# A spectral convolution layer: the w half of the inverse transform in eight channels at every second tile, and a later wait for the second half's additions

## The chip, the cores and the metric

One core of one Trainium2 chip runs the kernel. The time is device microseconds (us) of one execution, the median of a few runs. All data is fp32.

## What is computed

The input x is 16 images of 256 x 256 points with 64 channels (NHWC). The reference takes a real 2-D FFT over h and w of each channel, keeps 20 x 20 of the modes, mixes the channels of every kept mode with a complex 64 x 64 matrix, transforms back, and adds a linear layer and the input itself:

```python
fft = jnp.fft.rfftn(points, axes=(1, 2))
idx1 = jnp.concatenate([jnp.arange(H - M1 // 2, H), jnp.arange(0, M1 // 2)])
modes = fft[:, idx1, :M2, :]
modes = jnp.einsum('xyij,bxyj->bxyi', kernel, modes)
spec = jnp.zeros((B, H, Wr, C), dtype=fft.dtype)
spec = spec.at[:, idx1, :M2, :].set(modes)
ifft = jnp.fft.irfftn(spec, s=(H, W), axes=(1, 2))
return ifft + points @ w_lin.T + points
```

Because few modes are kept, every transform is a set of small matrix products with cosine and sine tables.

## The kernel before

There are three stages. **Stage one** (up to about 700 us) loads all 268 MB of x once and transforms it forward. **Stage two** (up to about 755 us) mixes the channels and leaves the spectrum of each image in `spec`. **Stage three** (the rest, and what the change touches) loads x once more, computes the output and stores it.

Stage three works in tiles: 128 rows of h by 32 columns of w by 64 channels, 1 MB in and 1 MB out. An image has TILES = 16 of them, and a pass of the loop over Q (64 passes) does four, t = 0 to 3. Four tiles live in the upper half of `ring`, one slot for each t; a result is written over its input and stored from there. Two tiles of one pair (t = 0, 1, then 2, 3) are the two h halves of the same 32 columns.

For each tile **TensorE** (`quarter`, L519 to L535) does, in this order:
- waits for the tile's load (L522) and for the copy that empties the banks of the last w transform (L523), then `turn_x` (L474) for halves 0, 1 and 2: four transposes each, which turn x so that channels lie on partitions, into banks 0, 1, 2;
- waits until all four additions of the tile before are done (L526, semaphore `added`), until the rows for this pair are there (L527, `now_in`), and for POOL's copies (L528, `copies_in`); then the fourth `turn_x`, into bank 3;
- `inverse_h(t)` (L494): eight matmuls, g = 0 to 3 by two halves, that transform the rows of the current image along h into banks 4 to 7. Matmul g writes bank 4 + g, from array rows 32g;
- waits for ScalarE's four copies of the turned x (L529 to L532), then `inverse_w(t, 0)` (L481): the w transform of four channels of the *next* image, 16 matmuls, into banks 0 and 1;
- `linear(0)` and `linear(1)` (L506): the linear layer, 32 matmuls each, added onto banks 4, 5 and 6, 7.

The other engines in stage three:
- **ScalarE** (`take_x`, L604) copies each turned half from its bank to `xt`.
- **VectorE** (L702 to L708) for each tile first takes the w transform's result out of banks 0 and 1 to `rows_all` (`take_group`, L686), then adds banks 4, 5, 6, 7 to x in the ring, one `add_x` (L693) each; the first two wait for `linear(0)`, the last two for `linear(1)`. Each adds 1 to `added`. A memset at L676 gives `added` a credit of 1, so that the wait at L526 for 4(4Q + t) + 1 means "all four additions of the tile before".
- **POOL** (`inverse`, L323) makes for each pair of tiles the rows that `inverse_h` reads (`rows_of`, L314), and for each tile the two copies of the spectrum that are the stationary side of `inverse_w` (`copy_group`, L303).
- **SyncE** (`inverse`, L259) waits for a tile's four additions, issues its store (L262), waits for the store of the tile before, and issues the load of the tile three ahead into the slot that this frees (L206).

All of these are orders written out by hand; nothing is planned by a scheduler. Before the loop, GROUPS = 16 w transforms (L537 to L540) prepare the first image.

Of the kernel before, what the change touches and what calls it, by code (L numbers as in the profile page):

```python
# [28 lines left out]
F32 = mybir.dt.float32  # L29
ALU = mybir.AluOpType  # L30

P = 128
H = W = 256
C = 64
KX = 20
KP = 11
ROWS = 2 * KP - 1
# [5 lines left out]
UNIT = 512  # L43
UNITS = TILES * TILE // UNIT
SLOTS_3 = 4
GROUPS = TILES
QUARTERS = TILES // 4
UW = UNIT // C
HALF = 64
# [18 lines left out]
def spectral_conv(nc, x, k_re, k_im, w_lin, t_h, t_w, t_id, t_iw, t_ih, out):  # L68
    NB = x.shape[0]
    BH = NB // 2  # L70
    with ExitStack() as ctx:  # L71
# [41 lines left out]
        hcol = spec[:, 16 * W:16 * W + 2 * ROWS * C]  # L113

        xt = sb("xt", [P, 4, UNIT], F32)
        copies = sb("copies", [PAIR, 2, HALF], F32)
        rows_now = sb("rows_now", [P, 2, UNIT], F32)
        credit = sb("credit", [P, 4], F32)

# [80 lines left out]
        def _(sp):  # L200
# [57 lines left out]

            def inverse(b, first, last):  # L259
                for j in range(TILES):  # L260
                    sp.wait_ge(added, b * UNITS + 4 * (j + 1) + 1)
                    sp.dma_start(x_tile(out, b, j), slot(SLOTS - SLOTS_3 + j % SLOTS_3)).then_inc(  # L262
                        stored[j % SLOTS_3], 16)
                    if (first and j == 0) or (last and j + SLOTS_3 - 1 >= TILES):
                        continue
                    before = (j - 1) % SLOTS_3
                    n = TILES // SLOTS_3 * b + (j - 1) // SLOTS_3 + 1
                    sp.wait_ge(stored[before], 16 * n)
                    j2 = j + SLOTS_3 - 1
                    load_again(b if j2 < TILES else b + 1, j2 % TILES)  # L270
# [9 lines left out]
        @block.gpsimd  # L280
        def _(pool):
            pool.memset(w_nat[:], 0.0).then_inc(w_zeroed, 1)
            pool.memset(copies[:], 0.0)
            pool.memset(credit[:, 0:1], 0.0).then_inc(now_used, 3)
            pool.wait_ge(h_done, NB * (TILES // 2))
            pool.memset(yrow, 0.0).then_inc(zeroed, 1)
            pool.wait_ge(modes_in, 2 * NB)

            def stationary(q, buf, at):

                wait(pool, mix_done, q - 1)
                pool.tensor_copy(mstat[buf], modes[:, bass.ds(at * MW, MW)]).then_inc(mstat_in, 1)

            stationary(0, 0, 0)
            stationary(1, 1, KP + 10)
            with pool.Fori(1, 10) as k:
                stationary(2 * k, 0, k)
                stationary(2 * k + 1, 1, k + KP)

            pool.wait_ge(s_act, KP)  # L300
            pool.wait_ge(s_dve, KP - 1)

            def copy_group(n, v, image, odd, after):  # L303

                if not (isinstance(n, int) and n < 2):
                    pool.wait_ge(iw_done, n - 1)
                for r in range(2):
                    src = sub(spec[HALF * odd:HALF * odd + MODES, :], image * (ROWS * C) + 4 * v + 2 * r,
                              [[1, 2], [C, ROWS]])
                    dst = sub(copies[HALF * r:HALF * r + MODES, :, :], v % 2 * HALF, [[CLASS, 2], [1, ROWS]])  # L310
                    pool.wait_ge(*(after if r == 0 else (copies_in, 2 * n + 1)))
                    pool.tensor_copy(dst, src).then_inc(copies_in, 1)  # L312

            def rows_of(m, wq, par):  # L314

                pool.wait_ge(now_used, 2 * m + 1)
                pool.wait_ge(copies_in, 2 * GROUPS + 4 * m)
                pool.nop(nofuse=True)
                src = sub(rows_all[0:ROWSPEC, :], par * WCLASS * C + wq * UW, [[WCLASS, C], [1, UW]])
                dst = sub(rows_now[0:ROWSPEC, :, :], wq % 2 * UNIT, [[UW, C], [1, UW]])  # L320
                pool.tensor_copy(dst, src).then_inc(now_in, 1)  # L321

            def inverse(b, par, image, last=False):  # L323

                pool.wait_ge(b_in, (b + 1) * GROUPS)
                for wq in range(TILES // 2):
                    m = b * (TILES // 2) + wq
                    rows_of(m, wq, par)
                    if last:
                        if wq == 0:  # L330
                            pool.memset(credit[:, 1:2], 0.0).then_inc(copies_in, 2 * GROUPS)
                        continue
                    for v in range(2 * wq, 2 * wq + 2):
                        n = (b + 1) * GROUPS + v
                        copy_group(n, v, image, 1 - par, (now_in, m + 1) if v % 2 == 0 else (copies_in, 2 * n))

            for n in range(GROUPS):
                copy_group(n, n, 0, 0, (copies_in, 2 * n) if n else (mstat_in, 2 * (KP - 1)))
            with pool.Fori(0, BH - 1) as i:
                inverse(2 * i, 0, i)  # L340
                inverse(2 * i + 1, 1, i + 1)
            inverse(NB - 2, 0, BH - 1)
            inverse(NB - 1, 1, None, last=True)


        @block.tensor
        def _(pe):
# [132 lines left out]

            def inverse_w(v, first_bank):  # L481

                for cc in range(2):
                    for g in range(4):
                        for r in range(2):
                            last = pe.matmul(bank[first_bank + r][CLASS * g:CLASS * g + ROWS,  # L486
# [4 lines left out]
                                             tile_position=(HALF * r, CLASS * g))  # L491
                last.then_inc(iw_done, 1)

            def inverse_h(t):  # L494

                hh, par = t % 2, t // 2
                for g in range(4):
                    rows = slice(CLASS * g, CLASS * g + ROWS)
                    for half in range(2):
                        last = pe.matmul(bank[4 + g][half * C:(half + 1) * C, :],  # L500
# [18 lines left out]
            def quarter(Q):  # L519

                for t in range(4):
                    pe.wait_ge(x_in[SLOTS - SLOTS_3 + t], 16 * (Q + 2 * NB + 1))  # L522
                    pe.wait_ge(b_in, 4 * Q + t + GROUPS)  # L523
                    for half in range(3):
                        turn_x(Q, t, half)
                    pe.wait_ge(added, 4 * (4 * Q + t) + 1)  # L526
                    pe.wait_ge(now_in, 2 * Q + t // 2 + 1)  # L527
                    pe.wait_ge(copies_in, 2 * (4 * Q + t + GROUPS + 1))  # L528
                    turn_x(Q, t, 3)  # L529
                    inverse_h(t)  # L530
                    pe.wait_ge(xt_in, 4 * (4 * Q + t) + 4)
                    pe.nop(nofuse=True)  # L532
                    inverse_w(t, 0)
                    linear(0)
                    linear(1)  # L535

# [78 lines left out]
        def _(dve):  # L615
# [57 lines left out]
                    kernels(2 * k + 2, 0)  # L673
                take_spread(k)

            dve.memset(credit[:, 2:3], 0.0).then_inc(added, 1)  # L676
            combine(0)
            kernels(2, 0)
            step(1)
# [6 lines left out]
            def take_group(n, v, odd, first_bank):  # L686

                dve.wait_ge(iw_done, n + 1)
                src = sub(bank[first_bank][0:ROWSPEC, :], 0, [[UNIT, 2], [1, 2 * WCLASS]])
                dst = sub(rows_all[0:ROWSPEC, :], odd * WCLASS * C + v * 4 * WCLASS, [[2 * WCLASS, 2], [1, 2 * WCLASS]])  # L690
                dve.tensor_copy(dst, src).then_inc(b_in, 1)  # L691

            def add_x(Q, t, s, r):  # L693
# [7 lines left out]
                take_group(n, n, 0, n % 2 * 2)  # L701
            with dve.Fori(0, QUARTERS * NB) as Q:  # L702
                for t in range(4):
                    n = 4 * Q + t + GROUPS
                    take_group(n, 4 * (Q % QUARTERS) + t, (Q // QUARTERS + 1) % 2, 0)
                    for s in range(2):
                        for r in range(2):
                            add_x(Q, t, s, r)  # L708
# [49 lines left out]
```

## Time and profile before

| | |
|---|---|
| median of 3 runs | 2293.05 us (2292.6 to 2303.97) |
| the profiled execution's own time | 2296.01 us |
| its span | 2294.2 us |
| TensorE busy / weight loads | 1984.4 us (86%) / 1385.0 us (60%) |
| VectorE, ScalarE, POOL busy | 847.3 us (37%), 778.2 us (34%), 222.3 us (10%) |
| moved by DMA | 819.56 MB, mean 357 GB/s |
| mean granted TensorE clock | 0.96 of full |

The span is the time of the profiled instructions of one execution; that execution's own time is 1.8 us more. Shares of busy time are means over three stages with different limits, so stage three has to be read by itself. TensorE works with several small matmuls at a time in different parts of its array; where the text says "start to start" it is the distance between the first instructions of two groups.

### The profile page before, as it was taken

Reading aid. Unit: us, or ns where it says so; the run is one execution under the profiler, and the core shown is the slowest. Engines: PE = TensorE matmul, PEld = TensorE weight load, DVE = VectorE, ACT = ScalarE, POOL = GpSimd, SP = SyncE. Lnnn points to the kernel's source line nnn. Section 1 sums busy time; section 2 is a strip of 40 time slices with the busy share of each in tenths; the row PEclk is TensorE's granted clock in tenths of the full one; section 3 lists DMA queues with packets and bytes.
Section 4 is the critical chain, followed back from the end, with each engine's and each line's share of the span. In section 5 each row is a group of like instructions: output and inputs, shape, how many; then the busy total and the mean of one; then the engine's idle time right before and its main releaser. Section 6 shows DMA issues by size and latency. Waiting matters only on the chain. (4 is left out here: it accounts for less than half of the span.)

```text
span 2294.2 us, 126070 instructions
## 1 busy us (share of the span) xinstructions
PE 1984.4 (86%) x56797; PEld 1385.0 (60%) x56797; DVE 847.3 (37%) x1454; ACT 778.2 (34%) x1311; POOL 222.3 (10%) x669
## 2 busy tenths in 40 slices
PE   5767676767789799999999999999999999999998
PEld 1333243333368577777777777777777777777776
DVE  0001010101023344544544454455445444544454
ACT  2323232323323133333333333333333333333333
POOL 0000000000011211111111111111111111111100
PEclk8989898998989799999999999999999999999999
DMA  9999999999967399999999999999999999999998
GB/s 399 421 422 422 422 422 422 422 422 422 422 174 186 114 344 356 356 354 359 355 355 355 358 356 354 358 355 353 356 360 354 355 356 358 355 354 357 357 355 314
DMA packets 163313, 819.56 MB, mean 357 GB/s; under 512 B 64493, under 2 KB 64853, under 8 KB 64981
## 3 DMA queue, kind: packets, MB, share of 16 engines
q1 hardware_dynamic: 163285, 819.16, 95.4%
q8 instruction: 21, 0.34, 0.1%
q14 instruction: 7, 0.06, 0.0%
HBM read 550.67 MB, written 268.44 MB: 357 GB/s over the span
## 5 line engine op out<-in xcount | busy, mean ns | idle before, releaser
L606 ACT COPY xt<-banks 128x512 f32<-128x512 f32 x1024 | 550.7, 592 | 982.2 <-PE banks L478 972.8
L697 DVE TENSOR_TENSOR ring<-banks,ring 128x512 f32<-128x512 f32 x1024 | 636.3, 684 | 87.0 <-PE banks L514 79.4
L478 PE MATMUL banks<-ident,ring 128*128 128x128 f32 x4096 | 561.1, 280 | 82.3 <-DVE ring L697 73.0
L514 PE MATMUL banks<-w_two,xt 64*64 64x64 f32 x32768 | 537.5, 220 | 6.4 <-issue 6.4
L478 PEld LDWEIGHTS banks<-ident,ring 128*128 128x128 f32 x4096 | 441.1, 141 | 163.1 <-issue 144.2
L514 PEld LDWEIGHTS banks<-w_two,xt 64*64 64x64 f32 x32768 | 502.0, 135 | 32.5 <-issue 6.8
L375 PE MATMUL banks<-ring,dft_h 128*32 128x512 f32 x2048 | 291.4, 704 | 185.7 <-DMA ring<-in_x 152.3
L691 DVE COPY held<-banks 117x256 f32 (+1 forms) x272 | 115.5, 424 | 697.7 <-PE banks L486 697.7
L375 PEld LDWEIGHTS banks<-ring,dft_h 128*32 128x32 f32 x2048 | 64.1, 120 | 382.1 <-issue 293.9
L500 PE MATMUL banks<-rows_now,inv_h 21*64 21x512 f32 x4096 | 286.1, 615 | 0.0
L556 ACT COPY spec<-banks 128x512 f32<-128x512 f32 x128 | 132.8, 1038 | 346.4 <-PE banks L375 346.4
L312 POOL COPY copies<-spec 40x42 f32 (+1 forms) x512 | 128.3, 251 | 1055.5 <-PE banks L486 1000.1
L171 DVE COPY spec<-banks 128x336 f32<-128x336 f32 x64 | 47.6, 744 | 442.7 <-PE banks L391 437.8
L486 PEld LDWEIGHTS banks<-inv_w,copies 40*21 40x21 f32 x8704 | 77.6, 98 | 216.5 <-issue 210.4
L486 PE MATMUL banks<-inv_w,copies 40*21 40x64 f32 x8704 | 125.3, 225 | 3.8 <-POOL copies L312 2.2
L321 POOL COPY rows_now<-held 117x512 f32<-117x512 f32 x128 | 78.0, 609 | 258.7 <-DVE held L691 179.0
L410 PEld LDWEIGHTS banks<-dft_w,spec 128*64 128x64 f32 x2688 | 93.9, 137 | 12.7 <-issue 12.7
L410 PE MATMUL banks<-dft_w,spec 128*64 128x80 f32 x2688 | 96.5, 233 | 0.0
L391 PEld LDWEIGHTS banks<-ident,spec 128*128 128x128 f32 x512 | 62.9, 153 | 40.2 <-ACT spec L556 40.2
L500 PEld LDWEIGHTS banks<-rows_now,inv_h 21*64 21x64 f32 x4096 | 59.8, 130 | 43.3 <-issue 43.3
L391 PE MATMUL banks<-ident,spec 128*128 128x128 f32 x512 | 66.7, 294 | 18.1 <-ACT spec L556 18.1
L192 DVE COPY held<-banks 128x200 f32 (+1 forms) x32 | 13.8, 508 | 152.8 <-PE banks L410 152.8
(35 smaller groups left out, 324.7 us busy)
## 6 DMA issues: line engine op xcount, KB each, us to landing
ring<-in_x SPq DMA_DIRECT2D x512, 1024.0 KB, 8.2
out_y<-ring SPq DMA_DIRECT2D x256, 1024.0 KB, 4.8
ring<-in_k_re SPq DMA_DIRECT2D x20, 320.0 KB, 3.5
ring<-in_k_im SPq DMA_DIRECT2D x20, 320.0 KB, 4.2
dft_w<-in_t_w SPq DMA_DIRECT2D x1, 320.0 KB, 18.5
inv_h<-in_t_ih SPq DMA_DIRECT2D x1, 128.0 KB
inv_w<-in_t_iw SPq DMA_DIRECT2D x1, 104.0 KB
ident<-in_t_id SPq DMA_DIRECT2D x1, 64.0 KB, 18.3
```

Of the source, the lines that this page charges most:

```text
L312: pool.tensor_copy(dst, src).then_inc(copies_in, 1)
L375: last = pe.matmul(bank[t % 2][32 * g:32 * g + 32, :], dft_h[:, hh, :], tile[:, :, 16 * g:16 * g + 16], start=hh == 0, stop=hh == 1, tile_ ...
L391: last = pe.transpose(bank[2 + j % 4][:, P * q:P * (q + 1)], hrow[:, c16 * W + wh * P:c16 * W + (wh + 1) * P], ident[:])
L410: last = pe.matmul(bank[6 + k // 6][half * C:(half + 1) * C, at:at + 2 * MODES], hcol[:, (wh * ROWS + m) * C:(wh * ROWS + m + 1) * C], dft ...
L478: last = pe.transpose(bank[half][:, P * q:P * (q + 1)], ring[:, at:at + P], ident[:])
L486: last = pe.matmul(bank[first_bank + r][CLASS * g:CLASS * g + ROWS, cc * WCLASS:(cc + 1) * WCLASS], copies[HALF * r:HALF * r + MODES, v % ...
L500: last = pe.matmul(bank[4 + g][half * C:(half + 1) * C, :], inv_h[rows, hh, half * C:(half + 1) * C], rows_now[rows, par, :], start=True, ...
L514: last = pe.matmul(o, xt[rows, 2 * s + q // 4, at:at + C], w_two[rows, :], start=False, stop=q == UW - 1, skip_group_check=True, tile_posi ...
L556: act.copy(sub(hrow, t * TILE_W, [[1, TILE_W], [W, 16]]), bank[t % 2][:].rearrange("p (w c) -> p w c", c=16)).then_inc(h_evac, 1)
L606: act.copy(xt[:, half, :], bank[half][:]).then_inc(xt_in, 1)
L691: dve.tensor_copy(dst, src).then_inc(b_in, 1)
L697: dve.tensor_tensor(x_unit, sub(bank[4 + 2 * s + r][:], 0, [[1, UW], [UW, C]]), x_unit, ALU.add).then_inc(added, 1)
```

## The change

The w transform (`inverse_w`, and with it `copy_group` and `take_group`) is done for eight channels at a time, at t = 1 and t = 3 only, in place of four channels at each tile. GROUPS is 8 in place of 16; the bank area, the buffer `copies` and the copies that fill and empty them are twice as wide. The waits for `b_in` and `copies_in` move with it to the tiles that need them.

The wait for the additions of the tile before is split. The credit of `added` is 3 in place of 1, so that L526's unchanged number now means "the first two additions of the tile before"; and a new wait inside `inverse_h`, ahead of g = 2, with a nop of its own, is for all four. The wait of the store is shifted by 2 for the same credit, and means what it did.

```diff
--- before.py
+++ after.py
@@ -43,7 +43,7 @@
 UNIT = 512
 UNITS = TILES * TILE // UNIT
 SLOTS_3 = 4
-GROUPS = TILES
+GROUPS = TILES // 2
 QUARTERS = TILES // 4
 UW = UNIT // C
 HALF = 64
@@ -113,7 +113,7 @@
         hcol = spec[:, 16 * W:16 * W + 2 * ROWS * C]
 
         xt = sb("xt", [P, 4, UNIT], F32)
-        copies = sb("copies", [PAIR, 2, HALF], F32)
+        copies = sb("copies", [PAIR, 2, P], F32)
         rows_now = sb("rows_now", [P, 2, UNIT], F32)
         credit = sb("credit", [P, 4], F32)
 
@@ -258,7 +258,7 @@
 
             def inverse(b, first, last):
                 for j in range(TILES):
-                    sp.wait_ge(added, b * UNITS + 4 * (j + 1) + 1)
+                    sp.wait_ge(added, b * UNITS + 4 * (j + 1) + 3)
                     sp.dma_start(x_tile(out, b, j), slot(SLOTS - SLOTS_3 + j % SLOTS_3)).then_inc(
                         stored[j % SLOTS_3], 16)
                     if (first and j == 0) or (last and j + SLOTS_3 - 1 >= TILES):
@@ -305,16 +305,16 @@
                 if not (isinstance(n, int) and n < 2):
                     pool.wait_ge(iw_done, n - 1)
                 for r in range(2):
-                    src = sub(spec[HALF * odd:HALF * odd + MODES, :], image * (ROWS * C) + 4 * v + 2 * r,
-                              [[1, 2], [C, ROWS]])
-                    dst = sub(copies[HALF * r:HALF * r + MODES, :, :], v % 2 * HALF, [[CLASS, 2], [1, ROWS]])
+                    src = sub(spec[HALF * odd:HALF * odd + MODES, :], image * (ROWS * C) + 8 * v + 4 * r,
+                              [[1, 4], [C, ROWS]])
+                    dst = sub(copies[HALF * r:HALF * r + MODES, :, :], v % 2 * P, [[CLASS, 4], [1, ROWS]])
                     pool.wait_ge(*(after if r == 0 else (copies_in, 2 * n + 1)))
                     pool.tensor_copy(dst, src).then_inc(copies_in, 1)
 
             def rows_of(m, wq, par):
 
                 pool.wait_ge(now_used, 2 * m + 1)
-                pool.wait_ge(copies_in, 2 * GROUPS + 4 * m)
+                pool.wait_ge(copies_in, 2 * GROUPS + 2 * m)
                 pool.nop(nofuse=True)
                 src = sub(rows_all[0:ROWSPEC, :], par * WCLASS * C + wq * UW, [[WCLASS, C], [1, UW]])
                 dst = sub(rows_now[0:ROWSPEC, :, :], wq % 2 * UNIT, [[UW, C], [1, UW]])
@@ -330,9 +330,7 @@
                         if wq == 0:
                             pool.memset(credit[:, 1:2], 0.0).then_inc(copies_in, 2 * GROUPS)
                         continue
-                    for v in range(2 * wq, 2 * wq + 2):
-                        n = (b + 1) * GROUPS + v
-                        copy_group(n, v, image, 1 - par, (now_in, m + 1) if v % 2 == 0 else (copies_in, 2 * n))
+                    copy_group((b + 1) * GROUPS + wq, wq, image, 1 - par, (now_in, m + 1))
 
             for n in range(GROUPS):
                 copy_group(n, n, 0, 0, (copies_in, 2 * n) if n else (mstat_in, 2 * (KP - 1)))
@@ -480,7 +478,7 @@
 
             def inverse_w(v, first_bank):
 
-                for cc in range(2):
+                for cc in range(4):
                     for g in range(4):
                         for r in range(2):
                             last = pe.matmul(bank[first_bank + r][CLASS * g:CLASS * g + ROWS,
@@ -491,10 +489,13 @@
                                              tile_position=(HALF * r, CLASS * g))
                 last.then_inc(iw_done, 1)
 
-            def inverse_h(t):
+            def inverse_h(Q, t):
 
                 hh, par = t % 2, t // 2
                 for g in range(4):
+                    if g == 2:
+                        pe.wait_ge(added, 4 * (4 * Q + t) + 3)
+                        pe.nop(nofuse=True)
                     rows = slice(CLASS * g, CLASS * g + ROWS)
                     for half in range(2):
                         last = pe.matmul(bank[4 + g][half * C:(half + 1) * C, :],
@@ -520,17 +521,20 @@
 
                 for t in range(4):
                     pe.wait_ge(x_in[SLOTS - SLOTS_3 + t], 16 * (Q + 2 * NB + 1))
-                    pe.wait_ge(b_in, 4 * Q + t + GROUPS)
+                    if t % 2 == 0:
+                        pe.wait_ge(b_in, 2 * Q + t // 2 + GROUPS)
                     for half in range(3):
                         turn_x(Q, t, half)
                     pe.wait_ge(added, 4 * (4 * Q + t) + 1)
                     pe.wait_ge(now_in, 2 * Q + t // 2 + 1)
-                    pe.wait_ge(copies_in, 2 * (4 * Q + t + GROUPS + 1))
+                    if t % 2:
+                        pe.wait_ge(copies_in, 2 * (2 * Q + t // 2 + GROUPS + 1))
                     turn_x(Q, t, 3)
-                    inverse_h(t)
+                    inverse_h(Q, t)
                     pe.wait_ge(xt_in, 4 * (4 * Q + t) + 4)
                     pe.nop(nofuse=True)
-                    inverse_w(t, 0)
+                    if t % 2:
+                        inverse_w(t // 2, 0)
                     linear(0)
                     linear(1)
 
@@ -673,7 +677,7 @@
                     kernels(2 * k + 2, 0)
                 take_spread(k)
 
-            dve.memset(credit[:, 2:3], 0.0).then_inc(added, 1)
+            dve.memset(credit[:, 2:3], 0.0).then_inc(added, 3)
             combine(0)
             kernels(2, 0)
             step(1)
@@ -686,8 +690,8 @@
             def take_group(n, v, odd, first_bank):
 
                 dve.wait_ge(iw_done, n + 1)
-                src = sub(bank[first_bank][0:ROWSPEC, :], 0, [[UNIT, 2], [1, 2 * WCLASS]])
-                dst = sub(rows_all[0:ROWSPEC, :], odd * WCLASS * C + v * 4 * WCLASS, [[2 * WCLASS, 2], [1, 2 * WCLASS]])
+                src = sub(bank[first_bank][0:ROWSPEC, :], 0, [[UNIT, 2], [1, 4 * WCLASS]])
+                dst = sub(rows_all[0:ROWSPEC, :], odd * WCLASS * C + v * 8 * WCLASS, [[4 * WCLASS, 2], [1, 4 * WCLASS]])
                 dve.tensor_copy(dst, src).then_inc(b_in, 1)
 
             def add_x(Q, t, s, r):
@@ -701,8 +705,8 @@
                 take_group(n, n, 0, n % 2 * 2)
             with dve.Fori(0, QUARTERS * NB) as Q:
                 for t in range(4):
-                    n = 4 * Q + t + GROUPS
-                    take_group(n, 4 * (Q % QUARTERS) + t, (Q // QUARTERS + 1) % 2, 0)
+                    if t % 2:
+                        take_group(2 * Q + t // 2 + GROUPS, 2 * (Q % QUARTERS) + t // 2, (Q // QUARTERS + 1) % 2, 0)
                     for s in range(2):
                         for r in range(2):
                             add_x(Q, t, s, r)
```

## Rows read from the trace of the kernel before

**Rows 1.** Page of the whole run: engines, and DMA's busy tenths in 40 slices.
```profile
PE 1984.4 (86%) x56797; PEld 1385.0 (60%) x56797; DVE 847.3 (37%) x1454; ACT 778.2 (34%) x1311; POOL 222.3 (10%) x669
...
DMA  9999999999967399999999999999999999999998
```

**Rows 2.** Stretches: us, busy of each engine, granted clock, DMA share, GB/s.
```profile
100.00:500.00 400.00, 279.57 (x3356) 138.41 (x3354) 38.30 (x60) 122.90 (x140) 0.00 (x0) 0.90 1.01 422
...
1400.00:1600.00 200.00, 189.21 (x6528) 141.76 (x6526) 98.83 (x170) 72.64 (x136) 27.42 (x85) 1.00 0.98 356
```

**Rows 3.** Groups by line and shape, 1000 to 2200 us.
```profile
L697 DVE TENSOR_TENSOR ring<-banks,ring 128x512 f32<-128x512 f32 x814 | 505.7, 684 | 63.7 <-PE banks L514 57.7
...
L312 POOL COPY copies<-spec 40x42 f32 x370 | 92.8, 251 | 800.4 <-PE banks L486 766.5 <-POOL copies L312 32.0 <-POOL rows_now L321 2.0
...
L691 DVE COPY held<-banks 117x256 f32 x204 | 86.6, 424 | 545.5 <-PE banks L486 545.5
L321 POOL COPY rows_now<-held 117x512 f32<-117x512 f32 x102 | 62.1, 609 | 166.1 <-DVE held L691 153.9
```

**Rows 4.** Waits, 1000 to 2200 us: waiter, releaser, us in all, times, longest.
```profile
POOL copies L312 <- PE banks L486: 833.7, 177, 5.3
...
PE banks L478 <- DVE ring L697: 58.5, 202, 0.4
```

**Rows 5.** TensorE in order of time, stage three: start us, us, group.
```profile
1504.06 1.53 PE L478 MATMUL banks<-ident,ring 128*128 128x128 f32 x12
1505.88 0.65 PE L478 MATMUL banks<-ident,ring 128*128 128x128 f32 x4 [0.29 <-DVE ring L697]
1506.46 1.11 PE L500 MATMUL banks<-rows_now,inv_h 21*64 21x512 f32 x16
1507.51 0.45 PE L486 MATMUL banks<-inv_w,copies 40*21 40x64 f32 x32
1507.88 2.10 PE L514 MATMUL banks<-w_two,xt 64*64 64x64 f32 x128
1510.11 1.52 PE L478 MATMUL banks<-ident,ring 128*128 128x128 f32 x12
```

**Rows 6.** VectorE and ScalarE in order of time, the same tiles.
```profile
1503.26 2.48 DVE L697 TENSOR_TENSOR ring<-banks,ring 128x512 f32<-128x512 f32 x4 [0.38 <-PE banks L514]
1508.31 0.42 DVE L691 COPY held<-banks 117x256 f32 x1 [2.56 <-PE banks L486]
1509.11 2.49 DVE L697 TENSOR_TENSOR ring<-banks,ring 128x512 f32<-128x512 f32 x4 [0.38 <-PE banks L514]
...
1504.75 1.57 ACT L606 COPY xt<-banks 128x512 f32<-128x512 f32 x3 [3.44 <-PE banks L478]
1506.57 0.58 ACT L606 COPY xt<-banks 128x512 f32<-128x512 f32 x1 [0.25 <-PE banks L478]
```

**Rows 7.** SyncE's issues, the same tiles; below them the DMAs of 1000 to 2200 us.
```profile
1505.77 0.34 SPq L262 DMA_DIRECT2D out_y<-ring  x1
1506.30 0.35 SPq L206 DMA_DIRECT2D ring<-in_x  x1
...
ring<-in_x SPq DMA_DIRECT2D x203, 1024.0 KB, 6.8
```

**Rows 8.** Stretches in columns as Rows 2; the last is a store alone.
```profile
1506.00:1506.50 0.50, 0.50 (x10) 0.33 (x11) 0.00 (x0) 0.32 (x1) 0.00 (x0) 1.00 0.55 229
1506.50:1507.00 0.50, 0.50 (x17) 0.19 (x16) 0.00 (x0) 0.43 (x1) 0.00 (x0) 1.00 1.02 426
...
1508.50:1509.00 0.50, 0.50 (x51) 0.50 (x43) 0.23 (x1) 0.00 (x0) 0.30 (x2) 1.00 1.12 262
1509.00:1509.50 0.50, 0.50 (x48) 0.50 (x43) 0.39 (x1) 0.00 (x0) 0.40 (x1) 1.00 0.83 180
...
2284.75:2287.50 2.75, 2.75 (x141) 1.84 (x144) 0.56 (x2) 0.58 (x1) 0.00 (x0) 1.00 0.93 381
```

**Rows 9.** TensorE at the loop's start: sixteen transposes in one row.
```profile
794.74 3.67 PE L478 MATMUL banks<-ident,ring 128*128 128x128 f32 x16
```

## The prediction, made before the change was built

> **What bounds the kernel now.** I read the page first: TensorE is busy 86% of the span, and DMA's busy tenths stand at 9 everywhere but at three slices in the middle [rows 1]. So two resources are candidates, and they must be compared inside stage three, the only stage that the change touches. In the stretches, a load-only part of stage one moves 422 GB/s at a DMA share of 1.01; stage three moves 356 GB/s at 0.98 with TensorE busy 95% [rows 2].
>
> The groups give the pace: 814 additions in 1200 us, four a tile, are 203.5 tiles, so 5.90 us a tile [rows 3]. In the waits TensorE waits for nothing but VectorE's additions: 202 times, 58.5 us, 0.29 us a tile. No wait for a load stands there [rows 4]. So the pace is set by TensorE with VectorE in its loop, and not by DMA; but DMA has only 2% left.
>
> The order of time shows the loop [rows 5, 6]. `linear(0)` is done about 1.05 us into the 2.10 us group, four additions run from 1503.26 to 1505.74, the fourth `turn_x` starts at 1505.88, although the twelve transposes ahead of it were over at 1505.59. Hence 1.82 us from the first transpose to the thirteenth. If nothing waited, twelve of them would take about 1.37 us (1.53 less the some 0.16 us by which a group's last record overlaps the next group).
>
> **Part 1, the split wait.** It removes the 0.29 us a tile that TensorE stood idle, and the start-up behind it: 1.82 becomes about 1.37, 0.3 to 0.45 us of the loop. The thirteenth transpose now needs two additions, over at about 1503.26 + 2.48 / 2 = 1504.5, long before 1505.4. The new wait, ahead of g = 2, needs the last addition of 1505.74, seen by TensorE some 0.14 us later, at 1505.88. `inverse_h` would start at 1504.06 + 1.37 + 0.58 = 1506.01. So the wait is over 0.1 us before its matmuls are due. Queued behind it on TensorE are g = 2 and 3, `inverse_w` and both linear parts; VectorE and ScalarE wait for those alone. What is late next is ScalarE: four copies from 1504.75, back to back at some 0.49 us start to start, end at 1506.8, and `inverse_h` ends at about 1507.05: 0.2 us of cover.
>
> A wait with its nop inside a stream is not a row by itself here. Lower end: nothing, or less (it cannot make the matmuls faster, so 0). Upper end: `inverse_h` runs sixteen records of 0.6 us in 1.05 us start to start [rows 3, 5], that is in two rounds of eight side by side; were its halves strictly one after the other, it would take two such times, 1.05 us more. The nearest row is the sixteen transposes of one row: the waits of L526 to L528 stand between the twelfth and the thirteenth, and where they were satisfied the sixteen took 3.67 us without a break, at the lower clock [rows 9]. I take 0.05 us and keep both ends.
>
> **Part 2, eight channels at every second tile.** TensorE: one `inverse_w` of 32 records takes 0.37 us start to start, or 0.45 us busy; its records follow each other every 7 ns ((0.45 - 0.22) / 31), so 64 take about 0.61 us. Two small ones cost 0.75, one large 0.61: 0.07 us less a tile. The even tiles go from `inverse_h` straight to `linear`.
>
> VectorE: two copies of 256 columns, 424 ns, become one of 512. Its price lies between 424 ns and the 684 ns of an addition of 512 columns [rows 3]; I take 0.69, since source and size are the addition's. In front of the additions there is room: the copy of 0.42 us ends at 1508.73 and the first addition starts at 1509.11 because `linear(0)` was not done, 0.38 us against 0.27 us more. No cost; without that cover it would be 0.27 us at every second tile, on an engine that is idle for half its time. POOL: two copies of 84 columns a pair for four of 42; between 251 ns and the 609 ns of 512 columns, so at most 0.2 us more a pair and rather less than before; POOL stood 833.7 of 1200 us waiting for TensorE [rows 4], which hides it. SyncE: the same wait by another number, the same DMAs. ScalarE: nothing.
>
> Before the loop, 8 large w transforms instead of 16: the same matmuls, half of the round trips over POOL and VectorE. I take 1 us, between 0 and 4.
>
> **TensorE's new demand** is 1.37 + 0.58 + 1.05 + 0.05 for turns and `inverse_h`, 0.31 for half of a large `inverse_w`, 2.03 for `linear` (2.23 at one tile in four, 1507.88 to 1510.11), 2.08 in the mean: 5.44 us a tile. If TensorE still set the pace, the gain would be 0.46 us a tile, 115 us in all.
>
> **What takes its place: DMA.** 2 MB must move in each tile. At 5.90 us the DMA share is 0.98. The missing 2% has a place: after the store's issue at 1505.77 the DMA engines run dry before it arrives, share 0.55 in 1506.0 to 1506.5, 229 GB/s [rows 7, 8], a loss of 0.22 us. Then the store runs at 426 GB/s, and its last part, with the next load queued behind it, at 262 and 180 GB/s while the share stays near 1 [rows 8]. A store with no load behind it moves 381 GB/s over a 2.75 us stretch. So the slow tail is inherent in a store followed by a load, and is not idle time that a faster TensorE could fill; the gap ahead of the store is. With everything queued the tile takes 5.90 x 0.98 / 1.00 = 5.78 us, or 5.90 x 0.98 / 1.01 = 5.72 if it gets as dense as in stage one. A TensorE that wants 5.44 us issues each store earlier, the DMA queue is never empty, and TensorE ends up waiting for loads. I take 5.76 us.
>
> **The sum,** against the profiled execution, 2296.0 us. The loop's first four tiles stall on other things; 250 tiles remain, each (5.90 - 5.76) = 0.14: 34 us. A load now lands well before it is needed: issued 1506.30, landed 6.8 us later at 1513.1, used by the tile three on from the one stored, 1504.06 + 2 x 5.90 = 1515.9. These 2.8 us are used up once: the last load lands, and its tile starts at once: 2.8 us. Before the loop 1 us. Together 38 us: 2258 us. The profiled execution lies 3 us above the median of the three runs (2293.05), so the median comes to 2255 us; I say 2256. About 0.5%, 11.5 us, is what a measurement of this kernel can tell from no change.
>
> **Rivals.**
> A. *The transfer rate is a ceiling already.* For it: stage three moves 356 GB/s, stretch after stretch. Against it: the load-only stretch moves 422 [rows 2], and the gap of 0.22 us is plainly idle. As a mechanism here: filling the gap only lengthens the slow tail of the store, the rate stays, and only the 2.8 us and the 1 us are left: 2289 us. Chance 0.14, no change within 0.5%. The Trainium skill (DMA: Bandwidth & Descriptors, Where 436 GB/s comes from) holds that for transfers between HBM and SBUF the HBM side binds, at about 358 GB/s a core; by that rule a tile takes 5.86 us and the kernel, by an estimate, some 2279. The stretch of 422 speaks against that figure as a limit on loads alone; for loads and stores mixed no row here does.
> B. *The DMA queue gets worse when it is full.* Place: the end of each load. Today a store arrives when the load is all but done, so no row shows a load's tail with a store queued behind it. A store's tail with a load behind it loses: from 1508.0 to 1509.5 some 246 GB/s against 426, about 0.6 us, up to 0.9 with the half microsecond after it. If a load's tail loses as much, the tile takes 6.4 to 6.6 us and the kernel 2410 to 2480. It decides from 0.14 us a tile on. Against it: a load reads HBM and writes SBUF, the store queued behind it reads SBUF, so unlike the store's tail the two don't use HBM at once. Chance 0.07.
> C. *The wait inside `inverse_h` breaks its concurrency.* Place: between g = 1 and g = 2. Price up to 1.05 us a tile against the 0.46 us that TensorE gains: 5.44 + 1.0 = 6.44, + 0.54 x 250 = 135 us, 2430 us. It decides from 0.46 us on; at half the price, 0.5 us, the tile stays at 5.9 and nothing changes. Against it [rows 9]. Chance 0.05 slower, and 0.03 more for no change.
> D. *DMA gives more than I think,* because the slow tail shrinks or shifts once the queue is always full. Down to TensorE's 5.44 us a tile it would be 2180 us; half of the way, 2220. Chance 0.08.
> E. *The change doesn't relieve TensorE,* since an addition's end or ScalarE's fourth copy takes the place of the wait removed. The additions have 0.1 us and ScalarE 0.2 us of cover, and DMA's pace leaves 0.3 us more; only a slip of 0.46 us a tile would undo the gain. It counts within A's chance.
>
> **How the numbers follow.** Forecast (5.72 to 5.80 us a tile, 2246 to 2266 us): 0.63. Faster by over 0.5%: 0.63 + 0.08 = 0.71. Within 0.5%: 0.14 + 0.03 = 0.17. Slower: 0.07 + 0.05 = 0.12. The range holds the forecast and its bounds, and reaches into D and towards A, to the middle between 2266 and A's 2289 and some more for the tiles before the steady pace: 2235 to 2284.
>
> **What would show it.** Right: the tile takes 5.72 to 5.80 us (additions in a 1200 us stretch: about 833 for 814); DMA share 1.00 and 361 to 367 GB/s; "PE banks L478 <- DVE ring L697" gone or under a quarter, and in its place a wait of L478 for the load of `ring`, about 0.3 us a tile; 136 copies at L691 for 272, at about 690 ns; 256 at L312 for 512; `inverse_h` still within 1.1 to 1.15 us. Wrong: `inverse_h` at 1.5 us or more (C); a share of 1.0 with GB/s at or under 356 (A, B); DMA share below 0.98 with TensorE waiting for ScalarE or VectorE (E); a tile under 5.7 us (D).

## The result, and the profile after

The changed kernel takes 2228.5 us (median of four runs, 2223.5 to 2235.2) against 2295.8 us for the kernel before beside it: a ratio of 0.970, with a 95% interval of 0.966 to 0.974. It is faster by 67 us, where 38 were forecast, and lies below the range.

The groups of the changed kernel by line and shape, 1000 to 2200 us, in the columns of [rows 3]:

```profile
L701 DVE TENSOR_TENSOR ring<-banks,ring 128x512 f32<-128x512 f32 x859 | 533.6, 684 | 309.4 <-PE banks L515 309.4
...
L610 ACT COPY xt<-banks 128x512 f32<-128x512 f32 x856 | 439.4, 600 | 759.7 <-PE banks L476 759.7
...
L695 DVE COPY held<-banks 117x512 f32 x107 | 74.0, 692 | 286.8 <-PE banks L484 286.8
...
L312 POOL COPY copies<-spec 40x84 f32 x184 | 60.0, 326 | 32.8 <-POOL rows_now L321 17.8 <-POOL copies L312 15.0
```

856 copies are 214 tiles: 5.61 us a tile for 5.90. Its waits in the same stretch, which answer to [rows 4]:

```profile
PE banks L476 <- DMA ring<-in_x: 41.1, 76, 1.4
```

TensorE's wait for VectorE's additions is gone from the list. In its place stand waits for loads, 0.2 us a tile. The order of time of two tiles, as [rows 5, 6, 7]:

```profile
1501.63 1.11 PE L501 MATMUL banks<-rows_now,inv_h 21*64 21x512 f32 x16
...
1502.68 2.10 PE L515 MATMUL banks<-w_two,xt 64*64 64x64 f32 x128
...
1505.05 1.97 PE L476 MATMUL banks<-ident,ring 128*128 128x128 f32 x16 [0.28 <-DMA ring<-in_x]
...
1506.42 0.34 SPq L262 DMA_DIRECT2D out_y<-ring  x1
...
1506.95 1.11 PE L501 MATMUL banks<-rows_now,inv_h 21*64 21x512 f32 x16
1507.61 0.35 SPq L206 DMA_DIRECT2D ring<-in_x  x1
...
1507.99 0.84 PE L484 MATMUL banks<-inv_w,copies 40*21 40x64 f32 x64
1508.76 2.10 PE L515 MATMUL banks<-w_two,xt 64*64 64x64 f32 x128
1509.10 0.69 DVE L695 COPY held<-banks 117x512 f32 x1 [2.71 <-PE banks L484]
```

The sixteen transposes are one unbroken group, and `inverse_h` starts 1.90 us after the first of them. The load is issued 1.19 us after its store here; before it was 0.53 us [rows 7]. The transfers, in the stretch that answers to [rows 2] and in its columns:

```profile
1400.00:1600.00 200.00, 191.91 (x6848) 150.95 (x6850) 99.07 (x159) 73.27 (x143) 20.19 (x48) 1.00 0.98 374
```

This is the line to look at. The DMA share is 0.98 as before, yet 374 GB/s pass instead of 356. The engines are not busier; each packet takes less time. Share times tile gives what the packets of a tile take: 0.981 x 5.90 = 5.78 us before, 0.981 x 5.61 = 5.50 us after, by the queue's line of each for 1000 to 2000 us (that of the kernel before stands further down):

```profile
q1 hardware_dynamic: 51343, 373.95, 98.1%
```

The prediction held the first number fixed, and counted on the other 2% of the tile, the time in which the engines are dry. That time did not shrink: it is 0.11 us a tile before and after. The whole gain is in the packets.

In the profiled executions the span falls by 60.8 us. From the first transposes of stage three to the end it is 1526.2 us before (768.05 to 2294.2) and 1456.5 after (776.91 to 2233.4), 69.7 us less; the 9 us lost ahead of it are no part of the change, since the first w transform starts anywhere between 754 and 764 us in the profiles of this study.

### The profile page after: what moved, and what is told of

It is laid out like the page before. It is cut to its first block, busy times and chain, and to the rows that moved or that the text cites. A ratio compares the mean times of both kernels' runs of the same rounds, so it can differ in the third digit from the quotient of the medians.

```text
span 2233.4 us, 125157 instructions
## 1 busy us (share of the span) xinstructions
PE 1945.1 (87%) x56797; PEld 1415.5 (63%) x56797; DVE 822.7 (37%) x1318; ACT 753.9 (34%) x1311; POOL 177.4 (8%) x413
## 4 chain that ended last, share of the span: by engine, by line
DMA 47%; PE 42%; issue 5%; DVE 4%; SPq 1%; ACT 1%; POOL 0%; ACTq 0%; DVEq 0%; POOLq 0%
DMA ring<-in_x 36%; DMA out_y<-ring 11%; PE banks L476 10%; PE banks L515 9%; PE banks L373 6%; PE banks L501 6%; DVE ring L701 4%; PE banks L408 3%; PE banks L433 2%; PE banks L484 2%; PE banks L389 2%; PE banks L358 1%; SPq L202 1%; PE banks L446 1%; ACT spec L560 0%
## 5 line engine op out<-in xcount | busy, mean ns | idle before, releaser
L610 ACT COPY xt<-banks 128x512 f32<-128x512 f32 x1024 | 526.4, 600 | 936.2 <-PE banks L476 936.2
L476 PE MATMUL banks<-ident,ring 128*128 128x128 f32 x4096 | 507.8, 278 | 56.5 <-DMA ring<-in_x 47.5
L476 PEld LDWEIGHTS banks<-ident,ring 128*128 128x128 f32 x4096 | 446.8, 141 | 83.7 <-DMA ring<-in_x 40.5
L695 DVE COPY held<-banks 117x512 f32 (+1 forms) x136 | 94.1, 692 | 355.4 <-PE banks L484 355.4
L484 PEld LDWEIGHTS banks<-inv_w,copies 40*21 40x21 f32 x8704 | 93.1, 98 | 111.4 <-issue 108.6
L484 PE MATMUL banks<-inv_w,copies 40*21 40x64 f32 x8704 | 116.6, 226 | 5.0 <-issue 3.3
L312 POOL COPY copies<-spec 40x84 f32 (+1 forms) x256 | 83.4, 326 | 58.3 <-POOL rows_now L321 21.5
```

The lines of the kernel that those rows point to most:

```text
L476: last = pe.transpose(bank[half][:, P * q:P * (q + 1)], ring[:, at:at + P], ident[:])
L610: act.copy(xt[:, half, :], bank[half][:]).then_inc(xt_in, 1)
```

## Experiments

All ratios are to the kernel before, timed on the same chip. Each profile is of one execution. "Packets" is the DMA share times the time of a tile, both from the queue's line for 1000 to 2000 us. That line gives the number of packets, the MB moved (2.097 MB are a tile) and the share of 16 engines. By an estimate, at the 422 GB/s of loads alone [rows 2] a tile's 2.097 MB would take 4.97 us. "Distance" is the time from the issue of a store to the issue of the next load.

### Which part of the change brings it

**e1_split**: the split wait alone, `inverse_w` as before.

> The kernel before with the split wait alone; the w transform stays at four channels a tile. Theory Q (DMA paces the changed kernel at 5.61 us a tile, because its queue is never empty): TensorE's own demand falls from 5.90 to about 5.51 us a tile, below what DMA gives, so this part alone brings nearly all: 2230 to 2245 us, 370 GB/s or more in stage three, TensorE waiting for loads at L478. Rival W (the wide w transform carries the gain): 2270 us or more.

Measured: 2230.2 us, ratio 0.970 (0.968 to 0.971), 373 GB/s, waits for loads of 45 us in 1100 at L478. **e2_wide**: the wide w transform alone.

```diff
-                    if g == 2:
-                        pe.wait_ge(added, 4 * (4 * Q + t) + 3)
-                        pe.nop(nofuse=True)
```
(an excerpt, against the changed kernel; the credit and the store's wait are back at 1 too)

> The changed kernel with the wait for all four additions put back ahead of the fourth turn; the wide w transform stays. Theory Q: TensorE still waits about 0.3 us a tile for VectorE, and saves 0.07 us a tile at the w transform: 5.8 us a tile, 2270 to 2290 us, 360 GB/s. Rival W: 2250 us or less.

Measured: 2294.6 us, ratio 0.997 (0.995 to 0.999), 358 GB/s, just above theory Q's range. TensorE waits for the additions again, by its waits from 1000 to 2200 us:

```profile
PE banks L476 <- DVE ring L698: 45.0, 153, 0.3
```

So the split wait alone brings the whole gain, the wide w transform alone 0.3% that does not add to it, and rival W falls.

### What DMA alone takes

**e3_light**: the changed kernel with `for q in (0, UW - 1)` in `linear`; six of eight column groups of the linear layer are left out.

> The changed kernel with the linear layer cut to two of its eight column groups (the others are left out of the output), so that TensorE needs about 3.9 us a tile; all transfers stay as they are. It shows what DMA alone takes for a tile. Theory Q: DMA already paces the changed kernel, so no more than 0.1 us a tile is gained: 5.5 to 5.6 us a tile, 2200 to 2228 us. Rival P (the slow stretches of the transfers come from TensorE's and VectorE's traffic during the linear layer, or TensorE still paces most tiles): 5.2 us a tile or less, under 2150 us.

Measured: 2198.5 us, ratio 0.956 (0.954 to 0.958), 380 GB/s, 5.52 us a tile: the tile within theory Q's range, the time 1.5 us below it. TensorE, with some 1.5 us less work a tile, waits for loads in most tiles, by its waits from 1000 to 2100 us:

```profile
PE banks L476 <- DMA ring<-in_x: 179.9, 138, 3.4
```

The time falls by 30 us only, so the transfers do pace the changed kernel. But 5.52 us is not what DMA alone takes, because the engines are dry for 3.7% of it:

```profile
q1 hardware_dynamic: 52202, 380.19, 96.3%
```

The packets take 5.31 us, against 5.50 in the changed kernel, though the bytes and the median distance (0.92 us for 0.94) are as there. So P, whose number is far off, keeps a part; it comes back below.

### The slow tail of the store

In the kernel before, a store's last part runs at 262 and 180 GB/s [rows 8]. Where does that come from, and why did it shrink?

**e4_loadfirst**: the changed kernel with the load issued ahead of the wait for the additions and of the store.

> The changed kernel with SyncE issuing the load of the tile three ahead before it waits for the additions and issues the store, so that a load is queued as soon as its slot is free. Theory Q: the queue is full already, so within 0.5% of the changed kernel. Rival R (DMA still runs dry around the late issues, or the order of load and store in the queue sets the slow tail): 1% faster or slower than the changed kernel.

Measured: 3062.5 us, ratio 1.331. Theory Q was wrong, and R, which allowed any difference over 1%, did not have this in mind: SyncE now waits for the landing of the last store *before* it issues the next one, and this store's place in the queue is behind the load just issued. One store and one load pass, then the queue is dry for the landing: 233 GB/s, 9.00 us a tile.

```profile
q1 hardware_dynamic: 31991, 232.99, 74.1%
```

Its packets take 0.741 x 9.00 = 6.67 us, the most of all kernels that move whole tiles, and here no load is behind a store: the next load is issued 8.4 us after it. What stands close is the store behind the load, 0.56 us in the median. So a store close behind a load costs as well, and more; in the changed kernel it comes 4.6 us after the load's issue.

**e5_instep**: a wait for the load in flight ahead of each store, so that all 16 DMA engines start each store together (against the changed kernel).

```diff
+                    if not (last and j + 2 >= TILES):
+                        sp.wait_ge(x_in[SLOTS - SLOTS_3 + (j + 2) % SLOTS_3],
+                                   16 * (QUARTERS * b + (j + 2) // SLOTS_3 + 2 * NB + 1))
+                        sp.nop(nofuse=True)
                     sp.wait_ge(added, b * UNITS + 4 * (j + 1) + 3)
```

> The changed kernel with one more wait on SyncE: the store is issued only when the load in flight has landed, so that the 16 DMA engines run dry and start every store together. DMA share times the time of a tile is what the packets take. Theory S (engines in step): stores that all engines start together, with the next load behind them, have the slow tail again, so the packets take 5.7 us a tile or more, as in the kernel before (0.98 x 5.90); the tile itself takes 6.5 to 7.2 us, since the queue is dry for some 0.7 us or more each time. Rival P (the slow tail depends on what TensorE and VectorE do just then): 5.5 us a tile or less, as in the changed kernel.

Measured: 2687.8 us (one run), a tile of 7.45 us at a share of 0.779, by the queue's line:

```profile
q1 hardware_dynamic: 38653, 281.40, 77.9%
```

Packets 5.80 us: the tail is back in full, under the changed TensorE program, though the tile is longer than S said. Rival P falls as the main cause. But this edit brings back two things at once: the engines in step, and the distance, 0.5 us in the median again, so it does not tell the one from the other.

**e6_lateload**: the kernel *before*, with a wait for the next tile's w transform ahead of the load.

```diff
+                    sp.wait_ge(iw_done, b * TILES + j + GROUPS + 2)
+                    sp.nop(nofuse=True)
                     sp.wait_ge(stored[before], 16 * n)
```

> The kernel before with the load issued later: SyncE waits for the w transform of the next tile first, some 1.8 us more after the store's issue. TensorE goes on to pace it, so the time stays within 0.5% of the kernel before. What is measured is the DMA share at the same pace. Theory S: the slow tail of a store needs a load queued behind it; with the load later, the share falls from 0.98 to 0.93 or less. Rival P: the slow tail comes with the linear layer's traffic and stays, share 0.97 or more. Rival F (every store that a load follows loses 0.6 to 0.9 us, whenever the load comes, the step of the prediction): 0.97 or more as well.

Measured: 2295.9 us, ratio 0.997 (0.996 to 0.9985), distance 2.5 us; the same bytes at a smaller share, 0.947: packets 5.58 us. Less than S wanted (0.93), but P and F, "0.97 or more", both fall: at the same pace, with the same work beside it, a later load makes the packets 0.2 us a tile cheaper. **g5_step_turn** and **g4_step_h** are the same with waits for `xt_done` (distance 1.0 us) and `now_used` (2.1 us).

> The kernel before with the load issued after the fourth turn of the next tile, some 1.0 us after the store instead of 0.5; TensorE goes on to pace it at 5.90 us and the engines stay in step. Theory D (the distance between a store and the next load sets the slow tail): the packets of a tile take 5.5 to 5.65 us, DMA share 0.95 or less. Rival S (the drift of the engines does it): 5.7 us or more, share 0.97 or more.

> The kernel before with the load issued after the h matmuls of the next tile, some 1.9 us after the store. Theory D: fewer slow packets still, the share 0.94 or less. Rival S: it lies between 0.98 and the 0.95 that a distance of 2.5 us gave, and the slow packets only move.

SyncE's issues of g5_step_turn in order of time:

```profile
1504.62 0.34 SPq L262 DMA_DIRECT2D out_y<-ring  x1
1505.76 0.35 SPq L206 DMA_DIRECT2D ring<-in_x  x1
```

The queue's line of g5_step_turn:

```profile
q1 hardware_dynamic: 48859, 355.84, 95.1%
```

That of g4_step_h:

```profile
q1 hardware_dynamic: 48876, 355.85, 94.9%
```

And that of the kernel before:

```profile
q1 hardware_dynamic: 48836, 355.65, 98.1%
```

One run each, 2300.4 and 2302.1 us beside 2300.2. Half a microsecond more between store and load takes the share from 98.1 to 95.1%; beyond 1 us nothing more is gained (theory D wanted 0.94 at 2.1 us and missed by a little). Rival S, "share 0.97 or more", falls as the main cause.

**f2_halves**: the changed kernel with each load and store cut in two and issued in turn.

> The changed kernel with each tile's load and store cut in two by rows of the tile (64 partitions each) and issued in turn: half a store, half a load, half a store, half a load. Rival F (the last three packets of an engine's store are slow whenever a load is behind): twice as many tails, 6.2 us a tile or more, over 2380 us. Theory S: no tail of its own, a finer mix: within 1% of the changed kernel, 2205 to 2250 us; two more issues a tile on SyncE, which has room.

Measured: 2600.3 us, ratio 1.129 (1.127 to 1.131), 7.1 us a tile at a share of 0.99: packets 7.1 us. S was wrong by far. The excess over 4.97 us is 2.1 us a tile in place of the changed kernel's 0.5. F's bound, 6.2 us or more, holds. But not for F's reason alone: there are twice as many changes from a store to a load, and the second half store stands 0.7 us behind the first half load, the order that was dear in e4_loadfirst. This run does not part the two, nor the smaller size. Its queue's line:

```profile
q1 hardware_dynamic: 45014, 295.08, 99.4%
```

### What to do with it

**f1_lateload**: the changed kernel with the load behind the next tile's h matmuls (`now_used`).

> The changed kernel with the load issued later: SyncE waits for the h matmuls of the next tile first. In the kernel before, a later load took the slow tail away but left the queue dry. Theory S (a full queue lets the engines drift apart, and drifting engines transfer faster than engines in step with a load behind the store): the queue runs dry at each tile again, so 1% or more slower than the changed kernel, over 2250 us, with the landings of a transfer within about 1 us of each other. Rival T (only the distance between a store and the next load matters, not the drift): as fast or faster, 2230 us or less.

Measured: 2199.9 us, ratio 0.955 (0.952 to 0.957), 379 GB/s, packets 5.45 us, median distance 1.7 us. Rival T was right. S's premise did not come about: the landings of a load still spread over 2.3 us and more. **g7_turn** (`xt_done`) and **g6_later** (`unit_done` of the next tile's first linear part) bracket it.

> The changed kernel with the load issued after the fourth turn of the next tile, about 0.6 us earlier than in f1_lateload. Theory D: between the changed kernel and f1_lateload, 2205 to 2225 us. Rival S: no different from the changed kernel, 2225 to 2232 us.

> The changed kernel with the load issued after the first linear part of the next tile, over 3 us after the store. Theory D: the tail is gone but the queue runs dry each time, so slower than f1_lateload, 2210 us or more, TensorE waiting more for loads. Rival: the gain grows, under 2195 us.

Measured: 2232.5 us, ratio 0.970 (0.968 to 0.973), for g7_turn: no gain, against theory D's number and close to S's. Its load is issued 0.84 us after the store in the median, no later than the changed kernel's 0.94, because there SyncE is already held by the landing of the store before. g6_later: 2333.8 us, ratio 1.014 (1.010 to 1.017), share 0.915, and 102 us of waits for loads in 1100: too late, the queue is dry.

**i1_split_late**: f1_lateload without the wide w transform.

> The kernel before with the split wait and with the load issued after the h matmuls of the next tile, but with the w transform at four channels a tile. If the transfers still set the pace (theory D), within 0.5% of f1_lateload, a ratio to the kernel before of 0.950 to 0.960. If TensorE's 0.07 us a tile of the wide w transform counts now, slower: 0.960 to 0.965.

Measured: 2181.6 us, ratio 0.950 (0.947 to 0.952): the fastest of all, just beyond what theory D allowed, and ahead of f1_lateload, which neither side expected (the two intervals just touch). The queue's line:

```profile
q1 hardware_dynamic: 53211, 387.44, 99.9%
```

A stretch of it, in the columns of [rows 2]:

```profile
1400.00:1600.00 200.00, 198.80 (x7152) 155.78 (x7144) 108.20 (x187) 75.98 (x148) 29.92 (x93) 1.00 1.00 389
```

5.41 us a tile, packets 5.41 us, TensorE busy 99%, 3.3 us of waits for loads in 1100. Both resources are used up at the same time.

**e7_actload**: the changed kernel with the loads on ScalarE's queue.

> The changed kernel with stage three's loads issued by ScalarE, on its own DMA queue, after its copies of each tile; stores stay on SyncE. Theory S: with two queues reads and writes are mixed on every engine and no store has a tail of its own, so stage three moves 380 GB/s or more and TensorE's own demand of 5.4 us a tile is the limit: 2185 to 2215 us. Rival F or a fixed limit of mixed traffic near 375 GB/s: 2225 us or more.

Measured: 2229.8 us, 2207 to 2253, ratio 0.973 (0.967 to 0.980). The profiled one (2207) moved 380 GB/s; the spread covers both S's range and F's, so it decides between neither. **f3_eight**: eight slots in stage three, which needed a loop body of eight tiles.

> The changed kernel with eight slots in stage three instead of four (the lower half of the ring is free there), so that a load is issued seven tiles ahead. Theory S: TensorE no longer waits for the slowest engine's part of a load (0.36 us a tile now), DMA is always fed: 5.4 to 5.5 us a tile, 380 GB/s or more, 2180 to 2212 us. Rival M (a limit of mixed traffic at about 375 GB/s whatever the queue holds): 2220 us or more, TensorE still waiting for loads.

Measured: 3440.9 us, ratio 1.498. A failed experiment: TensorE stood idle in "issue", waiting for nothing that the profile shows, 395 us ahead of its transposes and 400 us ahead of the linear layer's matmuls, while the page's queue for instructions moved far more than in any other run:

```profile
q8 instruction: 461, 7.55, 0.9%
```

The kernel before fetched 0.34 MB on that queue in the whole run. That these are TensorE's instructions, fetched anew in each pass, is inferred. What eight slots would bring is open.

## Why the prediction was wrong, point by point

- **The split wait: right.** The sixteen transposes run through, and the wait for VectorE is gone. The nop inside `inverse_h` costs nothing that shows: 1.05 us start to start (1501.63 to 1502.68) as before. Rival C is out, and so is E: TensorE waits for neither VectorE nor ScalarE.
- **TensorE's new demand: right in size.** I said 5.44 us a tile; i1_split_late, where TensorE is busy 99%, needs 5.41.
- **The wide w transform: mis-sized.** I took 0.61 us for the large one; it takes 0.77 (1507.99 to 1508.76), just what two small ones take (0.75). VectorE's copy (692 ns for 0.69 us) and POOL's (326 ns, within its bounds) were right, and hidden. Ahead of the loop 0.6 us were saved for the 1 us taken (13.93 and 13.32 us from the first w transform to the first turn). So this part brings nothing on top of the split wait (e1_split) and seems to cost some 12 us once the transfers are faster (0.955 of f1_lateload against 0.950 of i1_split_late; their intervals just touch). Why it costs is argued only: it makes the tiles uneven, with 0.77 us more on every second one.
- **DMA takes over: right.** e3_light and the waits for loads show it. The queue that is never empty did not come about: the share stayed at 0.98 where 1.00 was forecast.
- **"So the slow tail is inherent in a store followed by a load": this step failed.** From it came 5.76 us a tile, where 5.61 were measured; 0.15 us x 250 tiles are 38 us, more than the whole miss of 28. The forecast's 0.14 us a tile was to come from filling the dry gap, which brought nothing; the tail, which it held fixed, gave 0.28. The runs showed that the tail depends on how soon the load is issued behind the store: packets of 5.78 us at 0.5 us, 5.60 at 1.0, 5.59 at 2.1, 5.58 at 2.5, all with TensorE at the same pace (one profile each). In the changed kernel SyncE still has to wait for the landing of the store before, which comes later in a fuller queue (6.3 us from issue for 4.8), so the load is held back by itself, to 0.94 us in the median. I had the rows to doubt the step: a store alone moved 381 GB/s without a tail [rows 8]. I took "behind" for a yes or no, not for a time.
- **The same inside one kernel.** An 8 KB packet takes 309 ns in the median of each of the kernels named here; what the packets take beyond that, over a tile and 16 engines, measures the tail. In the changed kernel it is 0.70 us a tile where the load is issued 0.6 to 0.8 us behind its store (65 tiles of 900 to 2150 us), and 0.37 us at 1.3 to 1.8 us (42 tiles). So the distance is at work there too.
- **Left open.** The distance explains 5.78 to 5.60; the changed kernel's packets take 5.50. Two things go with the rest. First, the engines run out of step: by the semaphore events of its trace the sixteen landings of one load lie 2.7 to 3.0 us apart in the median, first to last, and 0.4 to 0.5 us apart before. At a distance of 0.8 to 1.0 us the tail is 0.54 us a tile in the changed kernel and 0.68 in g5_step_turn, whose engines are in step. Second, TensorE's load: at 0.6 to 0.8 us, with the engines in step, it is 0.80 us in the kernel before and 0.47 in e3_light, where three quarters of the linear layer are left out. So rival P is out as the main cause and not as a part. And e2_wide takes 5.69 us of packets at the very distance of the kernel before, 0.5 us. No run separates these. That a store's last packets contend with the reads of the load queued behind is a guess that fits; no run shows it.
- **Rivals.** A is out: a tile moves faster than before, and the Trainium skill's 358 GB/s (DMA: Bandwidth & Descriptors, Where 436 GB/s comes from) is passed by 374 GB/s here and 387 in i1_split_late, loads and stores mixed on one core. B is out for this order of issues, since the packets got cheaper. But a loss of B's kind exists: with a store close behind each load, e4_loadfirst took 6.67 us of packets a tile, beyond B's 6.4 to 6.6, and my argument against it, that the two don't use HBM at once, is not borne out there. D was right in kind, the slow tail did shrink, with 0.08 as its chance; its half of the way, 2220 us, was nearer than my forecast.

## What to carry to other kernels

A DMA share near 1 is no proof that the transfers have reached their rate: look at bytes beside it, and at how the rate moves within one period. When the pace passes to DMA, its cost per byte can change with the order and the distance of the issues, so a floor should be taken with a range as wide as the slow stretches that the trace shows, here from an estimated 5.0 us (everything at the rate of loads alone) to 5.8. And a wait that was put in to *delay* an issue (a load behind the next tile's h matmuls) can be worth as much as one that is taken out.

## What the runs showed of the hardware that was not expected

- A load issued 0.5 us behind a store of the same size on one queue cost some 0.2 us a tile more than one issued 1 us or more behind (98.1% against 95.1% of the same time for the same bytes).
- A store issued 0.56 us behind a load of the same size on that queue cost more still: 6.67 us of packets a tile, with no load near behind the store (e4_loadfirst, 74.1% of 9.00 us).
- With three quarters of the linear layer left out, the same bytes at the same median distance took 5.31 us of packets a tile for 5.50 (e3_light).
- Halving the transfers from 1 MB to 0.5 MB, stores and loads in turn, took the packets of a tile from 5.5 to 7.1 us; part of it can be the closer order of a store behind a load.
- With a loop body of eight tiles in place of four the queue for instructions moved 7.55 MB for 0.34, and the kernel took 1.5 times as long.
